# Projections of K, V and Q moved beside the edge sort of a graph kernel, and block one-hots moved to GpSimd

### Which function is being tuned?

```python
Q = (x @ Wq.T + bq).reshape(-1, 8, 32)      # K, V likewise: [6250, 256] each
scores = einsum('ehd,egd->ehg', Q[src], K[dst]) / sqrt(32)
msg = einsum('ehg,egd->ehd', softmax(scores), V[dst]) + edge_emb[edge_type]
x = layernorm(x + segment_sum(msg @ Wo.T + bo, src))
...
deg = segment_sum(1, dst)                   # with a self loop for each node
x = layernorm(x + two_gcn_layers(x, src, dst, edge_weight))
```

### Which lines change?

- The stores of `min_row` and `max_row` get a semaphore of their own; stage 1 no longer waits for them, the load of these rows in stage 2 does.
- In stage 2 the projections are gone. The block one-hots are made by GpSimd in two operations (`c_far` = block minus column number, then a comparison with zero); VectorE makes `c_ohr` alone and reads the column numbers from PSUM.
- The unpacking of target digits and records (eight VectorE operations at the start of the sort) is done in stage 2, most of it on GpSimd behind its one-hots.
- The six operations for the number of passes stand before the wait for the counts instead of at the end of stage 2.
- In the sort one node block is projected per two groups: its transpose and the Q product after the lookups of the even and the odd group, the K and V product in the middle of the odd group's lookups, all in one PSUM bank with single buffers; ScalarE copies three times, SyncE loads the block and stores two tiles. Groups 2 and 3 are written out ahead of the loop.

```diff
+        s_mr = sem("s_least_rows_stored")
...
-                sp.dma_start(min_row.rearrange("(c t) -> t c", t=P), span[:, 0:TC], allow_slow_non_contiguous=True).then_inc(s_dr, 16)
-                sp.dma_start(max_row.rearrange("(c t) -> t c", t=P), span[:, TC:2 * TC], allow_slow_non_contiguous=True).then_inc(s_dr, 16)
-                sp.wait_ge(s_dr, 64)
+                sp.dma_start(min_row.rearrange("(c t) -> t c", t=P), span[:, 0:TC], allow_slow_non_contiguous=True).then_inc(s_mr, 16)
+                sp.dma_start(max_row.rearrange("(c t) -> t c", t=P), span[:, TC:2 * TC], allow_slow_non_contiguous=True).then_inc(s_mr, 16)
+                sp.wait_ge(s_dr, 32)
...
+        xt_in, xT = carve(25300, P), carve(25428, P)
+        kv_out, q_out = carve(25556, 512), carve(26068, 256)
+        brow = carve(26400, 768)[0:1]
+        dig_i, hi_i, lo_i = (carve(18600 + TC * P * k, TC * P, I32) for k in range(3))
+        typ4 = carve(18600 + TC * P * 3, TC * P)
+        c_far = [carve(15400 + GT * NB * k, GT * NB).rearrange("p (t d) -> p t d", t=GT) for k in range(2)]
+        iota_c = PS[4][:, 0:P]
...
-                for k in range(2):
-                    sp.dma_start(xt_in[k], xpad[k * P:(k + 1) * P, :]).then_inc(s_xin[k], 16)
+                sp.wait_ge(s_mr, 32)
...
+                def onehots(g, b):
+                    ge(pool, s_cn, g - 1)
+                    nc.gpsimd.tensor_tensor(c_far[b], bT[:, bass.ds(g * GT, GT)].unsqueeze(2).to_broadcast([P, GT, NB]),
+                                            iota[:, 0:NB].unsqueeze(1).to_broadcast([P, GT, NB]), ALU.subtract).then_inc(s_fb, 1)
+                    pool.wait_ge(s_fb, g + 1)
+                    pool.sem_inc(s_go2, 1)
+                    nc.gpsimd.tensor_scalar(c_ohb[b], c_far[b], 0.0, None, ALU.is_equal).then_inc(s_ohb, 1)
+                onehots(0, 0)
+                onehots(1, 1)
+                si = Steps(pool, s_ini)
+                si.link(nc.gpsimd.tensor_copy(dig_i, dstT))
+                with pool.Fori(1, NG // 2) as i:
+                    onehots(i * 2, 0)
+                    onehots(i * 2 + 1, 1)
+                onehots(NG - 1, 0)
+
+                si.link(nc.gpsimd.tensor_scalar(typ4, dstT, 4.0, None, ALU.mult))
+                si.do(nc.gpsimd.tensor_copy(srcI, nodeT))
+                si.link(nc.gpsimd.tensor_tensor(typ4, typ4, typeT, ALU.add))
+                si.link(nc.gpsimd.tensor_copy(recI, typ4))
+                pool.wait_ge(s_dd, 2)
+                si.do(nc.gpsimd.tensor_copy(dhiT, hi_i))
+                si.link(nc.gpsimd.tensor_copy(dloT, lo_i))
...
+                nc.vector.tensor_copy(iota_c, iota[:, 0:P]).then_inc(s_io, 1)
+                dve.wait_ge(s_io, 1)
+
                 def onehots(g, b):
                     at_ = bass.ds(g * GT, GT)
                     ge(dve, s_cn, g - 1)
                     nc.vector.tensor_tensor(c_ohr[b], rT[:, at_].unsqueeze(2).to_broadcast([P, GT, P]),
-                                            iota[:, 0:P].unsqueeze(1).to_broadcast([P, GT, P]), ALU.is_equal).then_inc(s_oh, 1)
-                    nc.vector.tensor_tensor(c_ohb[b], bT[:, at_].unsqueeze(2).to_broadcast([P, GT, NB]),
-                                            iota[:, 0:NB].unsqueeze(1).to_broadcast([P, GT, NB]), ALU.is_equal).then_inc(s_oh, 1)
+                                            iota_c.unsqueeze(1).to_broadcast([P, GT, P]), ALU.is_equal).then_inc(s_oh, 1)
                 onehots(0, 0)
...
+                pw = Steps(dve, s_pw)
+                dve.wait_ge(s_wm, 32)
+                lo_g, hi_g = lomaxg[:, 0:T // GE], lomaxg[:, T // GE:]
+                pw.do(nc.vector.tensor_reduce(lo_g, lomax[:, 0:T].rearrange("p (g k) -> p g k", k=GE), AX.X, ALU.min))
+                pw.link(nc.vector.tensor_reduce(hi_g, lomax[:, T:].rearrange("p (g k) -> p g k", k=GE), AX.X, ALU.max))
+                pw.link(nc.vector.tensor_tensor(hi_g, hi_g, lo_g, ALU.subtract))
+                pw.link(nc.vector.tensor_reduce(lo_g[:, 0:1], hi_g, AX.X, ALU.max))
+                pw.link(nc.vector.tensor_scalar(passes[:], lo_g[:, 0:1], float(P), None, ALU.add))
+                pw.link(nc.vector.tensor_scalar(passes[:], passes[:], 7, None, ALU.arith_shift_right))
...
+                dve.wait_ge(s_ini, 1)
+                nc.vector.tensor_scalar(hi_i, dig_i, 7, None, ALU.arith_shift_right).then_inc(s_dd, 1)
+                nc.vector.tensor_scalar(lo_i, dig_i, P - 1, None, ALU.bitwise_and).then_inc(s_dd, 1)
...
-                    pe.wait_ge(s_oh, g * 2 + 2)
+                    pe.wait_ge(s_oh, g + 1)
+                    pe.wait_ge(s_ohb, g + 1)
                     for t in range(GT):
...
+                count(0, 0)
+                count(1, 1)
+                with pe.Fori(1, NG // 2) as i:
+                    count(i * 2, 0)
+                    count(i * 2 + 1, 1)
+                count(NG - 1, 0)
...
-                sp.wait_ge(s_ini, 8)
+                xnext = xpad2[4 * P:, :]
+
+                def load_x(m):
+                    ge(sp, s_xp, m)
+                    frm = xpad2[m * P:(m + 1) * P, :] if isinstance(m, int) else xnext[bass.ds(m * P - 4 * P, P), :]
+                    sp.dma_start(xt_in, frm).then_inc(s_xin, 16)
+
+                def store_kvq(m):
+                    sp.wait_ge(s_kvc, m + 1)
+                    sp.dma_start(kv_tab[bass.ds(m * P, P), :], kv_out).then_inc(s_kvs, 16)
+                    sp.dma_start(q_tab[bass.ds(m * P, P), :], q_out).then_inc(s_kvs, 16)
...
+                    if g % 2 == 1:
+                        load_x(g // 2 - 1)
+                        if g >= 6:
+                            store_kvq(g // 2 - 3)
...
-                with sp.Fori(5, NG // 2) as i:
+                with sp.Fori(5, NB + 1) as i:
                     group(i * 2, 0)
                     group(i * 2 + 1, 1)
+                    load_x(i - 1)
+                    store_kvq(i - 3)
                 group(NG - 1, 0)
+                store_kvq(NB - 2)
+                store_kvq(NB - 1)
...
+                def x_turned(m):
+                    act.wait_ge(s_xp, m + 1)
+                    ge(act, s_qp, m)
+                    nc.scalar.activation(xT, PS[7][:, 0:P], ACT.Copy).then_inc(s_xc, 1)
+
+                def kv_copy(m):
+                    act.wait_ge(s_kvp, m + 1)
+                    ge(act, s_kvs, m * 32)
+                    nc.scalar.activation(kv_out, PS[7], ACT.Copy).then_inc(s_kc, 1)
+
+                def q_copy(m):
+                    act.wait_ge(s_qp, m + 1)
+                    nc.scalar.activation(q_out, PS[7][:, 0:HD], ACT.Copy).then_inc(s_kvc, 1)
+
                 def group(g, i, b, more=True):
                     for t in range(GT):
+                        if t == 1 and b == 0 and (not isinstance(i, int) or i >= 2):
+                            q_copy(i - 2)
+                        if t == 1 and b == 1 and (not isinstance(i, int) or i >= 1):
+                            x_turned(i - 1)
+                        if t == 13 and b == 1 and (not isinstance(i, int) or i >= 1):
+                            kv_copy(i - 1)
...
-                act.wait_ge(s_ini, 8)
...
-                si = Steps(dve, s_ini)
...
-                si.do(nc.vector.tensor_scalar(typ4, dstT, 4.0, None, ALU.mult))
-                si.link(nc.vector.tensor_copy(dig_i, dstT))
-                si.do(nc.vector.tensor_copy(srcI, nodeT))
-                si.link(nc.vector.tensor_tensor(recI, typ4, typeT, ALU.add))
-                si.link(nc.vector.tensor_scalar(typ4.bitcast(I32), dig_i, 7, None, ALU.arith_shift_right))
-                si.link(nc.vector.tensor_copy(dhiT, typ4.bitcast(I32)))
-                si.link(nc.vector.tensor_scalar(dig_i, dig_i, P - 1, None, ALU.bitwise_and))
-                si.link(nc.vector.tensor_copy(dloT, dig_i))
...
-                pe.wait_ge(s_ini, 8)
...
+                def x_turn(m):
+                    pe.wait_ge(s_xin, m * 16 + 16)
+                    ge(pe, s_kvc, m)
+                    nc.tensor.transpose(PS[7][:, 0:P], xt_in, ident[:]).then_inc(s_xp, 1)
+
+                def kv_product(m):
+                    nc.tensor.matmul(PS[7], ones[0:1, :], brow[:, 0:512], start=True, stop=False)
+                    nc.tensor.matmul(PS[7], xT, wqkvT[:, 1:3, :].rearrange("p a f -> p (a f)"), start=False, stop=True).then_inc(s_kvp, 1)
+
+                def q_product(m):
+                    pe.wait_ge(s_kc, m + 1)
+                    nc.tensor.matmul(PS[7][:, 0:HD], ones[0:1, :], brow[:, 512:768], start=True, stop=False)
+                    nc.tensor.matmul(PS[7][:, 0:HD], xT, wqkvT[:, 0, :], start=False, stop=True).then_inc(s_qp, 1)
+
+                def group(g, b, m=None):
                     pe.wait_ge(s_oh3, g * 2 + 2)
                     pe.wait_ge(s_lt, g * CH + CH)
                     if not isinstance(g, int) or g >= 2:
...
                         for t in (2 * pr, 2 * pr + 1):
```

(74 more changed lines are left out.)

### What does the profiler show before the change?

How to read it: one execution, slowest core, us unless ns; L and a number is a source line. 1 busy time by engine, 2 the same in 40 slices (tenths; PEclk the granted TensorE clock), 3 DMA queues, 4 the chain that set the end, 5 groups by cost and what they waited for, 6 DMA issues and landing times. The chain is left out here.

```text
span 10372.6 us, 205563 instructions
## 1 busy us (share of the span) xinstructions
PE 5684.2 (55%) x66314; PEld 4863.7 (47%) x66314; DVE 5553.1 (54%) x14353; ACT 4192.8 (40%) x11148; POOL 7118.9 (69%) x7462
## 2 busy tenths in 40 slices
PE   6754444443677777777766654444444544444443
PEld 4444444443676776666655543333333333333332
DVE  7865555564777777777765543333333333333333
ACT  1265555554788888888866630000000000000001
POOL 0077777777777777777765527777777577777775
PEclk6555555555889889988987765555555555555555
DMA  2232222221777766776788942222222222222222
GB/s 88 81 110 97 104 99 104 99 101 66 216 205 205 206 206 205 205 205 206 206 166 153 152 96 52 53 53 52 53 53 52 51 52 52 53 52 53 52 53 53
DMA packets 470357, 1145.96 MB, mean 110 GB/s; under 512 B 179895, under 2 KB 224019, under 8 KB 443557
## 3 DMA queue, kind: packets, MB, share of 16 engines
q0 software_dynamic: 357888, 873.78, 33.1%
q1 hardware_dynamic: 110024, 259.95, 6.9%
q10 hardware_dynamic: 1949, 4.33, 0.1%
HBM read 1100.92 MB, written 39.84 MB: 110 GB/s over the span
## 5 line engine op out<-in xcount | busy, mean ns | idle before, releaser
L1498 POOL DMA_INDIRECT arena<-h_tab,arena x3232 | 3060.0, 947 | 1059.7 <-issue 973.5
L1576 PE MATMUL psum<-arena 128*128 128x128 f32 x6464 | 1673.2, 441 | 2398.8 <-DMA arena<-h_tab,arena 1727.3
L1576 PEld LDWEIGHTS psum<-arena 128*128 128x128 f32 x6464 | 1439.3, 328 | 2632.8 <-issue 2632.8
L960 ACT ACTIVATE arena<-arena,sortbuf 128x256 f32<-128x256 f32 x4864 | 2002.5, 494 | 554.3 <-PE psum L1149 548.0
L646 POOL DMA_INDIRECT recs<-arena x1616 | 1585.2, 981 | 928.7 <-issue 495.8
L1544 DVE TENSOR_SCALAR arena<-iota,arena,keepbuf 128x128 f32<-128x128 f32 x3232 | 1115.8, 364 | 1668.8 <-PE psum L1576 1233.6
L1137 PE MATMUL psum<-arena 128*128 128x128 f32 x9728 | 1478.9, 316 | 713.5 <-DVE arena L1041 505.1
L1137 PEld LDWEIGHTS psum<-arena 128*128 128x128 f32 x9728 | 1382.1, 225 | 886.8 <-issue 706.1
L1508 ACT ACTIVATE arena<-keepbuf 128x8 int32 x404 | 84.1, 208 | 3980.3 <-PE psum L1576 3930.4
L940 POOL DMA_INDIRECT sortbuf<-kv_tab,sortbuf x1216 | 1158.5, 953 | 446.8 <-issue 340.8
L940 POOL DMA_INDIRECT keepbuf<-kv_tab,sortbuf x912 | 865.5, 949 | 293.7 <-issue 261.3
(11 more groups left out here) (267 smaller groups left out, 8241.2 us busy)
## 6 DMA issues: line engine op xcount, KB each, us to landing
arena<-r_row SPq DMA_DIRECT2D x101, 1024.0 KB
arena<-node_row SPq DMA_DIRECT2D x101, 1024.0 KB
arena<-h_tab,arena POOLq DMA_INDIRECT x3232, 2.5
recs<-arena POOLq DMA_INDIRECT x1616
sortbuf<-kv_tab,sortbuf POOLq DMA_INDIRECT x1216
keepbuf<-kv_tab,sortbuf POOLq DMA_INDIRECT x912
kv_tab<-arena SPq DMA_DIRECT2D x49, 256.0 KB, 2.0
q_tab<-arena SPq DMA_DIRECT2D x49, 128.0 KB, 1.9
```

Of the source, the lines that this page charges most:

```text
L960: last = nc.scalar.activation(em[par][:, :, :, u, :], w4, ACT.Copy, scale=um[:, u:u + 1])
L1498: nc.gpsimd.indirect_dma_start(rows_in[t], None, h_tab[layer], bass.IndirectOffsetOnAxis(ap=idx[u][:, t % GE:t % GE + 1], axis=0)).then_in ...
L1576: nc.tensor.matmul(PS[t // GE][:, 0:P], ohw[t % 4], rows_in[t], start=t % GE == 0, stop=t % GE == GE - 1).then_inc(s_mm, 1)
```

### How long did it take before?

| what | value |
|---|---|
| median time, of 3 (range) | 10352.94 us (10336.9 to 10358.49) |
| profiled execution: its own time, its span | 10374.38 us, 10372.6 us |
| busy in the span: PE, DVE, ACT, POOL | 55%, 54%, 40%, 69% |
| granted TensorE clock, mean of the span | 0.631 |
| first to last start of stage 3's scatters | 490.92 to 2587.10 us |
| TensorE work of one node block in stage 2, mean of one: L520, L517, L521, L518, L515 | 998, 895, 561, 550, 419 ns |
| DMA share in 75 to 395 us, in 1500 to 2000 us | 0.21, 0.28 |

### What happened to the run time?

Run time stayed within half a per cent, up by 0.15%.

The changed kernel takes 10358.99 us, the median of 20 runs (10350.82 to 10385.11), beside 10347.58 us for the kernel before on the same chips. The ratio is 1.0015, 95% interval 1.0009 to 1.0020: slower by 0.15%, where the prediction's sum had 92 us less.

A forecast was written before the change was run, and what follows sets the result against it. Stage 2 was taken as bound by VectorE, after the change by GpSimd, the sort by GpSimd. Start 19, loop 60, pass count 4 and unpacking 9 sum to 92 us less: likeliest 10265 us, 8 in 10 between 10222 and 10312.

The forecast's parts named there:

- the prediction's sum: Whole kernel: 92 us less from stage 2's start, the counts' loop, the pass count and the unpacking; likeliest 10265 us.
- the counts' loop: Stage 2: GpSimd becomes the limit at 2.8 us a group, 283 us in all, about 60 us less.
- one-input comparison: Counts' loop, GpSimd: about 0.85 us on 784 elements, from its memset's 0.87 ns an element.
- two-input subtraction: Counts' loop, GpSimd: 1.6 us on 784 elements, put at twice a one-input operation, with no row measured.
- What VectorE alone needed: Stage 2 loop of the kernel before: bound by VectorE at 3.42 us a group, 345.9 us for 101 groups.
- The unpacking: Ahead of the sort, ending at 465.59 us: moving it into stage 2 gives 9 us.
- The start of stage 2: VectorE stood idle 20.2 us while the small rows were stored; about 19 us go.
- The pass count: Stage 2, 450.84 to about 455.5 us: it hides behind GpSimd's last groups, 4 us go.
- The sort: Bound by GpSimd's scatters: the added projections fit in the slack and the pace stays at 20.7 us a group.
- The rival of 1.2 us more a group: Sort: node block chain or transfers exhaust the slack, giving back 121 us, 10382 us; slower by over 0.2% had 0.05.
- The range: Whole kernel: 8 in 10 between 10222 and 10312 us; width mostly GpSimd's two-input operation, 0.4 us a group, 40 us.

### Why was the prediction wrong?

**The main cause: GpSimd's comparison.** The prediction made GpSimd the limit of the counts' loop, at 2.8 us a group: 0.85 for the one-input comparison, 1.6 for the two-input subtraction, the rest waits. The limit was named rightly, and the subtraction took 1.52. The comparison took 2.17, 2.5 times its estimate, and the group took 3.85, more than the 3.42 of the kernel before. The loop, forecast 283 us to VectorE's last one-hot and so some 60 shorter, took 388 and was 42 longer; up to the first read of the counts it was 49 longer. With the block one-hots back on VectorE the kernel took 10284 us in place of 10359 (loop 316 us in place of 396); with only the comparison moved to ScalarE the loop took 237 us and the kernel 10250. The step that failed was to price the comparison by a memset, at 0.87 ns an element (which makes 0.68 us for 784 elements; the 0.85 that was written down has no other source). In the changed kernel's trace GpSimd's casts of 1664 elements do take 1.57 us, 0.94 ns an element, but its tensor-scalar operations take 2.17 us for 784 elements and 4.42 for 1664, 2.7 to 2.8 ns an element, slower than its two-input operations on the same sizes, 1.52 us (1.9 ns an element) and 3.69 (2.2). The Trainium skill says of GpSimd against VectorE that one-input work is "roughly line-rate" (GPSIMD Engine Reference, 4.1 Engine selection): true of the casts here, not of a tensor-scalar.

**What VectorE alone needed.** The prediction called the counts' loop of before bound by VectorE at 3.42 us a group. VectorE's two one-hots take 3.08 us; most of the rest was waits for TensorE, busy for 292 of the 320 us from 75 to 395 with counts and projections. With the projections moved to the sort and both one-hots left to VectorE, the loop ran at 3.08: moving the projections gave some 31 us of the loop by itself, and handing the block one-hots to GpSimd cost 80.

**The unpacking, priced as free, cost 12 us.** The prediction counted 9 us for taking it from the start of the sort, and nothing for where it went. The 9 us came (9.4 to 0.4). But it now runs on GpSimd beside the prefix sum, and there small VectorE operations wait until GpSimd's instruction is over or nearly so: a cast of 49 elements 1.60 us in place of 0.19, an addition of 128 columns 2.98 in place of 0.23 (that one ahead of the first read of the counts). The two operations of the unpacking that stayed with VectorE stand in this stretch too, at 4.47 and 2.39 us beside a busy GpSimd; beside an idle one, in the run with all one-hots on VectorE, they took 1.03 and 1.02. From the first read of the counts to the start digits it took 14.4 us in place of 4.4, and from TensorE's last count 17.0 in place of the 4.5 measured with the unpacking put back to VectorE in the sort. In that run the casts took 0.19 again at the same granted clock of 0.50, so the clock was not the reason. The Trainium skill has the rule (SBUF — State Buffer, section Terms: VectorE and GpSimd share one port pair, "held for the full instruction"). The traces agree in the main: four of the held operations end within 0.15 us of GpSimd's instruction, the two on 1664 elements, each with 1.03 us of work of its own, 0.9 us behind it, the addition of 128 columns 0.95 us before it, and those with an input in PSUM (0.21 us in both kernels) and a reduction (1.77) are not held.

**The start of stage 2: right.** 19 us were counted, 18.1 came. That depends on the rest of the change: in the kernel before, with only this wait split off, stage 2 also began 18 us earlier and the kernel took 10339.9 us beside 10343.3, because TensorE then waited until 72 us for bias loads that had been issued behind the same slow stores. **The pass count: right** (4 counted, 4.7 came at the stage's end).

**The sort: right in its pace, for the reason given.** GpSimd's 20.7 us a group was forecast to stay, and 101 groups took 2098.6 us in place of 2096.2. The waits of the other engines moved (ScalarE now waits 13.7 us in every second group for the stores of the node block before), but VectorE still had time to spare: it waited for scatters 8 times in 300 us, 15 times before. The rival of 1.2 us more a group did not come.

**The sum.** The start gave 18.1, the pass count 4.7 and the start of the sort 9.0; the loop cost 49.0, the stretch behind it 10.0 and the rest of stage 2 and the sort 4.0. That is +31 us at the last scatter; two traces of each kernel give 31.3 both times. The medians say +11 in 20 runs and +22 in 10 others. The difference lies behind the sort, where identical code took 7727 to 7776 us in eight traces. So the sign is the loop's doing (with only the comparison moved to ScalarE it turned, 108 us under the change); how much of the 31 us a median shows is decided by something that these runs did not explain.

**The range.** Its width was said to be GpSimd's two-input operation, 0.4 us a group. The doubt was put on the operation that came out as estimated, and none on the other. A comparison off by 1.3 us a group is 133 us, the whole gain and more.

### What carries over to other kernels?

Work moved to an idle engine is priced with a row of that engine, that kind of operation and that size; a memset or a cast says nothing of a tensor-scalar, and a loop of 101 rounds multiplies the error by 101. Work that is off the path by its dependences can still hold the path when VectorE and GpSimd both work on on-chip memory: look at what the other engine does in those microseconds, and at which operands lie in PSUM. And a transfer issued earlier need not arrive earlier when a slow one was issued ahead of it on the same queue.

### What did the hardware show that was not expected?

- On GpSimd the two tensor-scalar operations here (a comparison with zero, a product with 4) are slower than a subtraction or an addition of two tensors of the same size: 2.17 us against 1.52 for 128x784, 4.42 against 3.69 for 128x1664, while a cast of 128x1664 takes 1.57. ScalarE took 0.86 us for an activation of 128x784.
- In the kernel before with only the wait for them split off, two stores of 6.5 KB (`min_row`, `max_row`) took 11 and 20 us to land, and TensorE got a 1 KB load, issued 2.7 us after the second on the same queue, only 16.6 us after its issue, when that store had all but landed. With the stores done it got the same load after 1.3 us.
- The mean of the same gather instruction of GpSimd was 947 to 957 ns in the eight traces. It stayed within 2 ns for the same program in two traces, the change 950 and 949, the kernel before 947 and 949; the two longest, 956 and 957, were seen in one trace each, so that they belong to the program is not shown.
